# Graph attention kernel: the operand stage in tile-group order, three preparatory terms on VectorE, and loads in another order

**Profiler page.** The page is one execution under the profiler, slowest core; times in us unless marked ns, Lnnn a source line. Parts: engine busy times, 40 slices in busy tenths (PEclk is TensorE's granted clock), DMA queues, the critical chain, the costliest instruction groups (busy, mean ns, idle before and its releaser), DMA issues. The chain is left out here.

```text
span 3125.3 us, 124905 instructions
## 1 busy us (share of the span) xinstructions
PE 2923.1 (94%) x49770; PEld 2168.0 (69%) x49770; DVE 2681.5 (86%) x5523; ACT 2275.4 (73%) x2654; POOL 2587.7 (83%) x1458
## 2 busy tenths in 40 slices
PE   7957999999999999999999999999998889999990
PEld 5435777777777777777777777777776867777760
DVE  6966888888888888988889888988897579999988
ACT  1267777777777777777777777777776567777773
POOL 4465999998898999999999989999999079888882
PEclk8979999999999999999999999999999999999995
DMA  6139899889999889998899898898987878898773
GB/s 245 48 132 342 146 167 165 157 155 161 159 166 163 157 158 168 165 165 158 157 171 165 166 150 160 164 164 168 160 158 144 294 152 158 163 165 163 155 140 89
DMA packets 1443985, 514.30 MB, mean 165 GB/s; under 512 B 1359503, under 2 KB 1417293, under 8 KB 1441357
## 3 DMA queue, kind: packets, MB, share of 16 engines
q1 hardware_dynamic: 1443532, 507.36, 82.7%
HBM read 105.30 MB, written 66.06 MB: 55 GB/s over the span
## 5 line engine op out<-in xcount | busy, mean ns | idle before, releaser
L583 POOL TENSOR_TENSOR low<-probs 128x1024 f16<-128x1024 f32 x1280 | 2395.7, 1893 | 358.3 <-ACT probs L870 255.0
L870 ACT ACTIVATE probs<-scores,shifted_max 128x2048 f32<-128x2048 f32 x640 | 1282.5, 2004 | 223.6 <-DVE shifted_max L1077 219.9
L736 PE MATMUL ps<-operands 128*128 128x512 f16 x2560 | 973.7, 380 | 7.9 <-DMA v_parts<-h_d 5.8
L737 PE MATMUL ps<-operands 128*128 128x512 f16 x2560 | 972.2, 380 | 0.0
L1072 DVE CUSTOM_DVE_ANT_0 scores<-ps,mask,neg_max 128x1024 f32<-128x1024 f32 x640 | 821.6, 1284 | 126.4 <-issue 73.3
L898 ACT COPY probsT<-ps 128x1024 bf16<-128x1024 bf16 x640 | 647.6, 1012 | 374.7 <-PE ps L745 374.7
L745 PEld LDWEIGHTS ps<-ident,probs 128*128 128x128 bf16 x10240 | 650.1, 98 | 370.0 <-issue 202.3
L1072 DVE CUSTOM_DVE_ANT_0 scores<-ps,mask 128x1024 f32<-128x1024 f32 x640 | 781.3, 1221 | 134.1 <-PE ps L737 124.0
L745 PE MATMUL ps<-ident,probs 128*128 128x128 bf16 x10240 | 780.5, 219 | 9.9 <-DVE probsT L1086 6.9
L756 PE MATMUL ps<-v_parts,probsT 128*128 128x64 f16 x10240 | 685.4, 193 | 5.5 <-issue 5.5
L755 PE MATMUL ps<-v_parts,probsT 128*128 128x64 f16 x10240 | 685.0, 193 | 1.4 <-DVE outs L1136 1.4
(11 more groups left out here) (156 smaller groups left out, 1734.7 us busy)
## 6 DMA issues: line engine op xcount, KB each, us to landing
operands<-hT_d SPq DMA_DIRECT2D x40, 512.0 KB, 4.3
operands<-hT_d SPq DMA_DIRECT2D x80, 256.0 KB, 4.0
v_parts<-h_d SPq DMA_DIRECT2D x40, 512.0 KB, 4.9
probsT<-low SPq DMA_TRANSPOSE x1280, 3.5
z_d<-outs SPq DMA_DIRECT2D x38, 512.0 KB, 3.9
h_d<-probs SPq DMA_DIRECT2D x32, 512.0 KB, 5.9
hT_d<-probsT SPq DMA_DIRECT2D x32, 512.0 KB, 5.3
scores<-z_d SPq DMA_DIRECT2D x32, 512.0 KB, 4.9
```

What stands on the lines that cost most here:

```text
L583: pool.tensor_tensor(low[:, u, w], probs[:, u, w], high[:, u, w], ALU.subtract).then_inc(sem(f"low{half}"), 1)
L736: pe.matmul(ps[:, b, :], hi_lo[:, p, t * P:(t + 1) * P], hi_lo[:, p, w], start=True, stop=False)
L737: scored = pe.matmul(ps[:, b, :], hi_lo[:, p, t * P:(t + 1) * P], lo_hi[:, p, w], start=False, stop=True)
L870: act.activation(probs[:, 1 - u, :], scores[:, 1 - u, :], ACT.Exp, bias=shifted_max[:, 1 - u:2 - u], scale=-1.0, accum_out=row_sum[:, held ...
```

**Old kernel.**

- time, median of three: 3122.71 us (3119.36 to 3128.4)
- profiled execution, its time and span: 3127.07 us, 3125.3 us
- busy PE, DVE, ACT, POOL: 94%, 86%, 73%, 83%
- granted TensorE clock, mean: 0.974
- `a` issued, and its median time to landing: 3.14 us, 5.5 us
- products of `a` with w0 on TensorE (L617, L618), from and to: 17.66 to 31.7 us
- DVE copies of the weights (L957, L961): 3.5 us in all
- one mask from a slot while POOL is idle (L965, at 24.30 us): 1.88 us
- neighbour matmul 128x512 (L628), mean: 387 ns
- POOL part of one unit (L552 + L555): 0.397 + 0.670 us
- POOL product of the own-node term (L536), mean of 16: 1.99 us
- ScalarE copies of one unit (L850, L842, L837): 1.012, 1.018, 0.592 us

**Reference program.**

```python
x = layernorm(x + L0(x, adj));  x = layernorm(x + L1(x, adj))     # x (8, 2048, 64) f32, adj (2048, 2048) int32

def L0(inp, adj, W_w, W_b, a):
    h = einsum('bnf,of->bno', inp, W_w) + W_b;  h[:, 0] = 0
    mask = (adj[1:, :] > 0)
    neigh = einsum('ji,bjf->bif', mask, h[:, :N - 1])
    s = einsum('bif,fi->bi', h, a[:64]) + einsum('bif,fi->bi', neigh, a[64:]);  s[:, 0] = 0
    return leaky_relu(s[:, :, None] * h.sum(axis=1)[:, None, :], 0.01)

def L1(x, graph, Wh, bh, Wo, bo, gamma, beta):
    mask = graph + eye(N) > 0
    h = einsum('bnc,hdc->bhnd', x, Wh)                     # 4 heads
    z = leaky_relu(concat_heads(gat(h, mask, bh)), 0.2)    # gat: softmax(h h^T, masked) h + b
    z2 = leaky_relu(gat(einsum('bnk,dk->bnd', z, Wo), mask, bo), 0.2)
    return layernorm(z2) * gamma + beta
```

**Modification.** Loads are issued in another order, with semaphores of their own (`w0_loaded`, `a_loaded`, `rows_loaded`), and x comes in four quarters, each for all batch elements. The products of `a` no longer wait for the other weights; the 123 transposes of the identity ahead of them become two f32 matmuls. DVE makes x's remainders and the own-node products, in the loop of the masks. Unit k is batch element k % 8 of tile group k // 8, waits only for the tiles of its group, and the first two are split ahead of the last two reciprocal roots; ACT normalizes the last two tiles after the first unit's copies. 24 instead of 32 transposes of the identity stand ahead of layer 1.

```diff
+        def unit(k):
+            return k % B, k // B
@@ sync
+            sp.dma_start(w_nat[0:D, 0:D], w0).then_inc(sem("w0_loaded"), 16)
+            sp.wait_ge(sem("twice_cleared"), 1)
...
+            sp.dma_start(a_in, a).then_inc(sem("a_loaded"), 16)
+            def load_x(q):
+                w = slice(q * G * D, (q + 1) * G * D)
+                sp.dma_start(xs[:, :].rearrange("p (b n) -> p b n", b=B)[:, :, w],
+                             x.rearrange("b (p t) c -> p b (t c)", t=NT)[:, :, w]).then_inc(sem(f"x_loaded{q}"), 16)
+            load_x(0)
+            load_adj(0)
...
+            load_x(1)
+            load_adj(1)
...
+            load_x(2)
+            load_adj(2)
+            load_x(3)
-            with sp.Fori(0, B - 1) as b:
-                serve_units(b)
+            for k in range(UNITS - 4):
+                store_h(k)
+                store_hT(k)
@@ gpsimd
-            for k in range(NT):
-                pool.wait_ge(sem(f"x_loaded{k // 8}"), 16 * B)
-                pool.wait_ge(sem("hi_made"), k + 1)
-                remainder = pool.tensor_tensor(pair(col(h_lo, k, BD)), x_btc[:, :, k, :], pair(col(h_hi, k, BD)), ALU.subtract)
...
-            for k in range(NT):
-                since(pool, sem("s1_made"), k - 1)
-                pool.tensor_tensor(pair(work[:, k % 2, :]), x_btc[:, :, k, :], aT[:, k:k + 1, 0:D].to_broadcast([P, B, D]),
-                                   ALU.mult).then_inc(sem("s1_prod"), 1)
+            def part_step(k, u):
+                b, q = unit(k)
+                pool.wait_ge(sem("x1_done"), 4 * q + 4)
...
             for i in range(NT):
+                if i == NT - 2:
+                    part_step(0, 0)
+                    part_step(1, 1)
...
-            pool.wait_ge(sem("x1_done"), NT)
@@ tensor
-            for _ in range(123):
-                pe.transpose(banks16(7, 1)[:, 0:P], ident_h[:, :], ident_h[:, :])
-            pe.wait_ge(sem("weights_loaded"), 16 * 13)
+            for _ in range(2):
+                pe.matmul(ps[:, 7, :].rearrange("p (o n) -> p o n", o=4), ident[:, :], ident[:, :].rearrange("p (o n) -> p o n", o=1).to_broadcast([P, 4, P]),
+                          start=True, stop=True)
+            pe.wait_ge(sem("w0_loaded"), 16 * 5)
...
-            pe.wait_ge(sem("x1_done"), NT)
+            pe.wait_ge(sem("neigh_free"), NT)
...
-            for _ in range(32):
+            for _ in range(24):
                 pe.transpose(banks16(0, 1)[:, 0:P], ident_h[:, :], ident_h[:, :])
@@ scalar
-            normalize(NT - 2)
-            normalize(NT - 1)
+            def first_units(k, w, b):
+                p1_step(k, w, b)
+                if isinstance(k, int) and k == 0:
+                    normalize(NT - 2)
+                    normalize(NT - 1)
@@ vector
+            def low_x(k):
...
+                dve.scalar_tensor_tensor(pair(col(h_lo, k, BD)), x_btc[:, :, k, :], node_on[:, k:k + 1], pair(col(h_hi, k, BD)),
+                                         ALU.mult, ALU.subtract).then_inc(sem("lo_made"), 1)
...
+            dve.wait_ge(sem("a_copied"), 4)
             for k in range(NT):
-                (mask; from k = 8 on, two sums of own-node products)
+                if k:
+                    for j in (2 * k - 1, 2 * k):
+                        if j < NT:
+                            low_x(j)
+                    make_mask(k)
+                v = work[:, k % 2, :]
+                dve.tensor_tensor(pair(v), x_btc[:, :, k, :], aT[:, k:k + 1, 0:D].to_broadcast([P, B, D]), ALU.mult).then_inc(sem("s1_prod"), 1)
+                dve.wait_ge(sem("s1_prod"), k + 1)
+                dve.tensor_reduce(s1[:, k, :], pair(v), AX.X, ALU.add).then_inc(sem("s1_made"), 1)
```

More of the change, by code:

```diff
@@ L320, in _ @@
         def _(sp):
[L321 to L327, removed]
+            sp.dma_start(w_nat[0:D, 0:D], w0).then_inc(sem("w0_loaded"), 16)
             sp.wait_ge(sem("twice_cleared"), 1)
             for k in range(2):
[L330 to L338, removed]
+                sp.dma_start(w0_twice[k * D:(k + 1) * D, k * D:(k + 1) * D], w0).then_inc(sem("w0_loaded"), 16)
+                sp.dma_start(w0_twice[k * D:(k + 1) * D, P + k:P + k + 1], b0.rearrange("(c o) -> c o", o=1)).then_inc(sem("w0_loaded"), 16)
+            sp.dma_start(a_in, a).then_inc(sem("a_loaded"), 16)
[3 more added lines that the diff above has]
+                             x.rearrange("b (p t) c -> p b (t c)", t=NT)[:, :, w]).then_inc(sem(f"x_loaded{q}"), 16)
             def load_adj(k):
@@ L344, in _ @@
             load_x(0)
-            for k in range(3):
-                load_adj(k)
+            load_adj(0)
+            sp.dma_start(w_nat[:, D:3 * D].rearrange("p (k c) -> p k c", k=2),
+                         wh.rearrange("(k h) d c -> (h d) k c", k=2)).then_inc(sem("weights_loaded"), 16)
+            sp.dma_start(w_nat[0:D, 3 * D:7 * D], wo).then_inc(sem("weights_loaded"), 16)
             load_x(1)
+            load_adj(1)
+            sp.dma_start(bh_rows[:, :, :].rearrange("p h d -> p (h d)"),
+                         bh.rearrange("h d -> (h d)").rearrange("(o n) -> o n", o=1).to_broadcast([P, H * D])).then_inc(sem("rows_loaded"), 16)
+            for k, row in enumerate((b0, bo, gamma, beta)):
+                sp.dma_start(rows[:, k, :], row.rearrange("(o c) -> o c", o=1).to_broadcast([P, D])).then_inc(sem("rows_loaded"), 16)
+            load_x(2)
+            load_adj(2)
+            load_x(3)
             for k in range(3, NT):
@@ L357, in _, with store_h, store_hT @@
                         sp.dma_start(shifted[lo + 1:hi + 1, BD:2 * BD], h_lo[lo:hi, (NT - 1) * BD:NT * BD]).then_inc(sem("shifted_in"), 16)
[L359 to L375, removed]
-            with sp.Fori(0, B - 1) as b:
-                serve_units(b)
+            def store_h(k):
+                b, q = unit(k)
+                sp.wait_ge(sem("p1_lo"), k + 1)
+                sp.dma_start(h_d[:, b * H:(b + 1) * H, q * G * P:(q + 1) * G * P],
+                             h_parts(k % 4).rearrange("p (h n) -> p h n", h=H)).then_inc(sem(f"h_stored{k % 4}"), 16)
+            def store_hT(k):
+                b, q = unit(k)
+                sp.wait_ge(sem("p1_hT_a"), k + 1)
+                sp.wait_ge(sem("p1_hT_b"), k + 1)
+                sp.dma_start(hT_d[b * H * P:(b + 1) * H * P, q * G * P:(q + 1) * G * P].rearrange("(h q) n -> q h n", h=H),
+                             hT_parts(k % 4).rearrange("p (h n) -> p h n", h=H)).then_inc(sem(f"hT_stored{k % 4}"), 16)
+            for k in range(UNITS - 4):
+                store_h(k)
+                store_hT(k)
             def load_part(i, parity, k):
@@ L395, in _ @@
                 load_part(0, 0, k)
-            serve_units(B - 1)
+            for k in range(UNITS - 4, UNITS):
+                store_h(k)
+                store_hT(k)
             for k in range(OPERAND_DMAS):
@@ L521, in _ @@
             pool.tensor_copy(node_h[:, :], node_on[:, 0:2]).then_inc(sem("node_made"), 1)
-            for k in range(NT):
-                pool.wait_ge(sem(f"x_loaded{k // 8}"), 16 * B)
-                pool.wait_ge(sem("hi_made"), k + 1)
-                remainder = pool.tensor_tensor(pair(col(h_lo, k, BD)), x_btc[:, :, k, :], pair(col(h_hi, k, BD)), ALU.subtract)
[L527 to L533, removed]
-            for k in range(NT):
-                since(pool, sem("s1_made"), k - 1)
-                pool.tensor_tensor(pair(work[:, k % 2, :]), x_btc[:, :, k, :], aT[:, k:k + 1, 0:D].to_broadcast([P, B, D]),
-                                   ALU.mult).then_inc(sem("s1_prod"), 1)
+            def part_step(k, u):
+                b, q = unit(k)
+                pool.wait_ge(sem("x1_done"), 4 * q + 4)
+                since(pool, sem("p1_xT"), k - 1)
+                gate(pool, "pool")
+                x1 = col(xs, b * 4 + q, G * D).rearrange("p (s c) -> p s c", s=G)
+                pool.tensor_copy(x_parts(u)[:, :, 0, :], x1).then_inc(sem("x1_hi"), 1)
+                pool.wait_ge(sem("x1_hi"), k + 1)
+                gate(pool, "pool")
+                pool.tensor_tensor(x_parts(u)[:, :, 1, :], x1, x_parts(u)[:, :, 0, :], ALU.subtract).then_inc(sem("x1_lo"), 1)
             for i in range(NT):
+                if i == NT - 2:
+                    part_step(0, 0)
+                    part_step(1, 1)
                 w = slice(i % 2 * B, (i % 2 + 1) * B)
@@ L568, in _ @@
             for t in range(NT):
-                part_step(2 * t, 0)
-                part_step(2 * t + 1, 1)
+                if t:
+                    part_step(2 * t, 0)
+                    part_step(2 * t + 1, 1)
                 mask_step(t)
@@ L603, in _ @@
             pe.wait_ge(sem("pool_const"), 7)
-            for _ in range(123):
-                pe.transpose(banks16(7, 1)[:, 0:P], ident_h[:, :], ident_h[:, :])
-            pe.wait_ge(sem("weights_loaded"), 16 * 13)
+            for _ in range(2):
```

(42 more changed lines are left out.)

**Estimate beforehand.** DVE was to bound pass 1 up to about 62 us, then TensorE, and the stores the operand stage; 3122.7 - 8.5 - 11 = 3103, taken as 3104 us because DVE is nearly full in pass 1, range 3096 to 3113.

**Effect.** Change in run time: -0.48%.

After the change the median is 3112.16 us (3105.89 to 3115.71, 13 runs) against 3123.93 us (3119.36 to 3136.68, 13 runs). The ratio is 0.9952 with an interval of 0.9941 to 0.9963, that is 15 us less (11.5 to 18.4). The ratios of the experiments are to runs of the kernel before that stand beside them, with medians of 3127.62 and 3127.76 us. The profiled run took 3115.71 us, with a span of 3113.9 against 3125.3 us before.

The account below looks back on a forecast made before the run.

Parts of the forecast that it names:

- the front: Layer 0, pass 1: DVE sets the pace to about 62 us, then TensorE; ends near 92, 8 to 9 us gained.
- the operand stage: Ahead of layer 1: its length is fixed by the stores, so starting them earlier gives about 11 us.
- all behind: Layer 1 and everything after it: should keep their length, as the change acts on the first 300 us only.
- the start of pass 1: First neighbour matmul: at about 29.5 us instead of 39.5, 10 us earlier, with products of `a` ending near 24.
- VectorE's stall: Pass 1: a DVE row of 20.82 us over POOL's remainders, TensorE 5.62 us busy of 10; claimed to go.
- The forecast's own sum: Operand stage: first store 19.5 us behind DVE's phase before, second now 11, units about 2.7 each; about 11 us gained.

Follow-up runs that it names:

- front part of the change alone: Kernel after with the operand stage of before put back; new load order, f32 warm-up, terms on VectorE and 24 transposes stay: 3116.8 us, ratio 0.9956.
- the operand stage alone: Kernel before with only the new operand stage: units in tile-group order, first two split early, last two tiles normalized behind the first unit: 3112.97 us, ratio 0.9949.

**Why the prediction was right, and which of its steps missed.**

The forecast was 3104 us, in a range of 3096 to 3113, from 8.5 us gained in the front (layer 0) and 11 in the operand stage, with all behind unchanged. Measured were 3112.2 us and a ratio of 0.9952, 15 us less (11.5 to 18.4). Direction and range held, the range by 0.8 us. Of the steps, the start of pass 1 came as forecast. The gain of the front and that of the operand stage were both mis-sized, and by luck their errors cancelled; that all behind keeps its length was wrong, and so was the reason given for VectorE's stall.

**Main cause.** The kernel is faster because layer 1 starts earlier. The first of ScalarE's 640 exponentials, which stands at its start, comes at 282.0 instead of 301.2 us, 19.2 us, and the forecast sum was 19.5. With the front part of the change alone that point moved by 13.4 us and the time fell to 0.9956 of before; with the operand stage alone it moved by 4.3 us and the time fell to 0.9949. In the latter 5.4 of the 11.2 us that the profiled span lost lie in the second operand stage, where nothing was changed; why is open.

**The start of pass 1 was right.** The products of `a` were to end near 24 us and the neighbour matmuls to begin near 29.5. They began at 28.4 us, 11.1 us earlier, since the products of `a` no longer wait for the other weights: they ran from 9.1 instead of 17.7 us.

**The front was undersized.** It was to gain 8 to 9 us, for VectorE would set the pace at 4.6 us a tile. VectorE did set it: masks came every 4.4 us up to the eighth, and TensorE was 7.99 us busy of 10 from 50 to 60 us. But VectorE's normalizing phase began at 91.3 instead of 104.0 us: 12.7 us gained. Pass 1 ended at 88 us, not at 92, because the eighth mask began at 57.7 us and not at 62: the first mask was made at 15 us, the second followed the copies of the weights at once, at 31.0 us, and the six turns from there, of four other operations and a mask, took 4.4 us each, not 4.6.

**The operand stage was oversized.** It was to gain 11 us, with the first store before put at 19.5 us behind VectorE's normalizing phase and that phase's end at 187 us. Both fit a reading of busy and DMA shares in 10 us windows. The timeline of before has the phase's end at 188.7 us and the first store at 203.2, 14.5 us behind it. With the change the first two stores come at 179.8 and 189.0 us, 3.8 and 13.0 behind its end at 176.0, where 5 and 11 were forecast. The forecast's own sum, 19.5 - (11 - 2.7), is then 14.5 - (13.0 - 2.7) = 4.2 us, and the operand stage alone moved the first exponential by 4.3. In the whole change it moves by 6.5 us more than the phase does (19.2 - 12.7). The front gave 4.2 us more than the 8.5 in the sum and the operand stage 4.5 less than 11: that the two make 19.2 for 19.5 is luck.

**"All behind it keeps its length" was wrong.** Of the 19.2 us the profiled run kept 11.4. VectorE pauses in the straight code at the end of layer 1 and in the last stage, with no releaser, for 3.8, 3.6 and 3.9 us, where before there were 1.8 and 3.0. The stretches around them, exponentials 505 to 512 and 513 to 640, are 5.3 and 7.0 us longer; against that the second operand stage is 6.0 us shorter. The change made VectorE's program 45 instructions longer, and the place of the later code does this. With 45 more instructions, all idle waits, at the head of VectorE's program and nothing else changed, the kernel before went from 529.5 to 537.4 us in the last 128 exponentials, and its time to 1.0024 (1.0009 to 1.0039) of before. With 211 more such instructions in the kernel after, 256 instructions beyond the length of before, the pauses were back at the exponentials of before and the two stretches took 28.3 and 529.9 us for the 28.6 and 529.5 of before. The ratio was then 0.9929 (0.9907 to 0.9952) against 0.9952 (0.9941 to 0.9963), although layer 1 started 3.6 us later; the intervals overlap, so this gain in time is likely and not shown.

The Trainium skill, page "Runtime: NRT & Kernel Launch", section "Instruction fetch mechanics", says that an engine's code is refilled in blocks of 16 KiB, 256 instructions, and that a taken branch whose target is outside the two pages held has to wait for a fetch. The runs agree with a period of 256: lengths that differ by 256 have their pauses at the same exponentials, lengths that differ by 45 at others. They don't tell it from a shorter one that divides it, and VectorE's fetches are half such a block. VectorE's pauses end 8 to 66 us behind its last branch, in straight code; the page's rule on branches fits TensorE's pauses below, not these. Why code is fetched late just there is open.

**Taking VectorE's stall to need the move of the terms was wrong.** In the kernel before one mask stood for 20.82 us beside GpSimd's remainders, and this was to go because the remainders left GpSimd. With the remainders and the own-node products put back on GpSimd, and the new order of loads kept, no mask took over 3 us, TensorE was 10.00 us busy of 10 where it had been 7.99, and layer 1 started 4.6 us earlier. That kernel took 3095.4 us, 0.9889 of before (0.9867 to 0.9910). So the new loads and the shorter wait for `a` made the front's gain, and the move took some of it back, first by filling VectorE (9.93 us of 10), then by making its program longer. The Trainium skill, page "SBUF — State Buffer", section "SBUF: two separate sides", calls the pair of ports that VectorE and GpSimd share an exclusive lock, which the one that starts first has for its whole instruction, with the other fully blocked. The kernel with the terms on GpSimd agrees: where a mask (1.88 us alone) and a remainder (1.15) meet, they take 2.5 to 3.0 and 2.8 us, one waiting for the other in turn. The kernel before goes beyond it: its mask was let in only after GpSimd's whole row of 17 instructions without a gap, and ended 1.7 us behind it, about the time of one mask alone. Why VectorE lost for a whole row in one kernel and took turns in the other was not found.

**The small change that was passed over.** The prediction gave no price to 24 instead of 32 transposes ahead of layer 1. With 32 in the new kernel the time was 3172.6 us, ratio 1.0148, and TensorE paused 3.6 us in each turn of layer 1's loop, 14 times and 50 us in all. Each time its branch back to the loop's start came 0.6 us ahead of the pause, and within the pause a transfer of 16 KB on the other instruction queue, which ended 1.8 to 1.9 us before the next matmul; over the whole execution there were 14 such transfers more than with 24 (409 against 395). So with 32 the loop has to fetch code once more in each turn, and TensorE waits for it. With 24, TensorE's program is 256 instructions shorter than that of before, and the pauses are absent, as they were before. Idle instructions in place of the eight transposes were not tried on TensorE, but the transposes themselves cost 0.5 us and the waiting is for the fetch.

**Left open.** The 2.8 us lost over the first 16 exponentials, and the second operand stage, which takes 103 to 107 us in every kernel that has a part of the change, against 110.9 and 110.1 in the two that have none. For this reason too the times of the two parts alone (16 and 14 us) do not add up to that of both (15).

**What to carry to other kernels.**

Where straight code and loops follow a stage, adding or taking instructions ahead of them is a change to them too. Compare a late stretch of both traces by counted landmarks, look at the engine's waits that have no releaser and at the transfers of the instruction queues in them, and try the same kernel with idle instructions at its head before giving the difference to the work. Moving an operation to the engine that sets the pace needs more of a reason than one long row on it. First see whether the long row stays when only the order of the loads is changed. And read the start of a stage from the timeline, not from the share of a 10 us window.

**What the hardware showed that I had not expected.**

Sixteen more instructions on TensorE ahead of a loop, eight transposes that cost 0.5 us themselves, made the kernel 60 us slower (3172.6 against 3112.2 us), 50 of them in waits for a fetch of code, one in each turn of the loop. Forty-five instructions that only waited for what stood already, in an idle stretch of VectorE, made another 7.5 us slower (2.8 to 12.2). Between the end of a 16 KB fetch and the next matmul in such a turn lay 1.8 to 1.9 us. A wait on a semaphore that stands already still costs time in such numbers: 212 instructions of them kept VectorE from 3.2 to 24.7 us, about 0.1 us each.
